# Unread products of the identity ahead of TensorE's waits for the last weight chunks

## What was changed

A helper `busy_work` multiplies the identity with a broadcast identity, 256 columns in float32, into the bank that the following group overwrites. From place 24 of the stream on, `chunk` issues it ahead of the wait: once for a v chunk, twice for an o or q chunk, not for the last o chunk. That makes 1, 2, 2, 1, 2, 1 and 2 products ahead of places 24 to 30. Nothing reads what they write.

```diff
+            def busy_work(dst):
+                pe.matmul(dst[:, 0:2 * P], ident[:], ident[:].unsqueeze(1).to_broadcast([P, 2, P]), start=True, stop=True)
+
-            def chunk(kind, n, quarter=None):
+            def chunk(kind, n, quarter=None, dst=None):
                 at = place(kind, n)
+                if dst is not None and at >= place("v", CHUNKS - 3) and quarter in (None, 0):
+                    for _ in range({"k": 1, "q": 2, "v": 1, "o": 2}[kind]):
+                        busy_work(dst)
                 if at < len(ORDER) - 2:
                     pe.wait_ge(weights_in[at % RING], 16 * (at // RING + 1))
...
                 def project(dst, kind, n):
-                    w = chunk(kind, n).rearrange("p (c j t) -> p c j t", c=DC, j=4)
+                    w = chunk(kind, n, dst=dst if plan is fast else None).rearrange("p (c j t) -> p c j t", c=DC, j=4)
...
                 def by_weights(dst, kind, turned, u, quarter=None):
                     n, j = divmod(u, plan.per_chunk)
-                    w = chunk(kind, n, quarter).rearrange("p (c j t) -> p j c t", c=DC, j=4)
+                    w = chunk(kind, n, quarter, dst if plan is fast and u < plan.units - 1 + (kind == "q") else None).rearrange("p (c j t) -> p j c t", c=DC, j=4)
```

## The computation

```python
x = x + gelu(layernorm(x) @ ((w1.T @ w2.T) * sparse_mask) + b2)
h = rmsnorm(layernorm(x)) * ln_weight             # and x below is layernorm(x) + out
q, k, v = h @ w_q.T, ctx @ w_k.T, ctx @ w_v.T     # 32 heads of 128
out = softmax(q @ k.T + bias, masked) @ v @ w_out.T
x = x + layernorm(x) + out
x = x + (layernorm(x) @ ffn_weight.T + ffn_bias + lora)
```

## Baseline

| what | before |
|---|---|
| median of three runs | 134.26 us |
| the profiled execution | 134.29 us, span 132.5 us on core 3, the slowest |
| spans of cores 0 to 7 | 131.9, 130.7, 130.9, 132.5, 130.6, 132.2, 132.3, 130.6 us |
| busy share: TensorE, VectorE, ScalarE, GpSimd | 77%, 32%, 21%, 10% |
| chain that ended last, by engine | TensorE 47%, DMA 38%, issue 7%, VectorE 4% |
| granted clock of TensorE, 95 to 105 us, cores 0 to 7 | 0.66, 1.00, 0.83, 0.66, 1.00, 0.67, 0.54, 0.66 |
| the same, 105 to 110 us | 0.94, 0.77, 0.96, 1.00, 0.59, 0.97, 0.89, 1.00 |
| the same, 110 to 115 us | 0.72, 0.88, 0.70, 1.00, 0.73, 1.00, 1.00, 1.00 |

### Profiler output for the unedited kernel

How to read it: one execution, slowest core, us unless ns; L and a number is a source line. 1 busy time by engine, 2 the same in 40 slices (tenths; PEclk the granted TensorE clock), 3 DMA queues, 4 the chain that set the end, 5 groups by cost and what they waited for, 6 DMA issues and landing times.

```text
span 132.5 us, 2347 instructions; the slowest of 8 cores (130.6 to 132.5 us)
## 1 busy us (share of the span) xinstructions
PE 101.9 (77%) x978; PEld 61.0 (46%) x978; DVE 41.8 (32%) x119; ACT 27.9 (21%) x69; POOL 13.8 (10%) x30
## 2 busy tenths in 40 slices
PE   0599999999405776969698998886349968778991
PEld 0244543443204414828274947655123927354590
DVE  0400345066940102345353232525002132501152
ACT  0320101052460001021322132321100132132320
POOL 3030000006686000000000000000000000000050
PEclk9999999999995555599999999999975799999998
DMA  3986999999999999999999999999999999999202
GB/s 105 281 251 191 305 320 304 341 349 329 331 326 366 326 356 344 336 339 336 341 336 344 317 341 331 341 329 319 346 324 344 336 341 339 283 254 292 81 0 79
DMA packets 8162, 39.28 MB, mean 296 GB/s; under 512 B 1394, under 2 KB 1778, under 8 KB 4180
## 3 DMA queue, kind: packets, MB, share of 16 engines
q1 hardware_dynamic: 7440, 38.87, 88.9%
q10 hardware_dynamic: 708, 0.22, 0.8%
HBM read 38.82 MB, written 0.26 MB: 295 GB/s over the span
## 4 chain that ended last, share of the span: by engine, by line
PE 47%; DMA 38%; issue 7%; DVE 4%; ACT 1%; DVEq 0%
DMA weights<-chunk 35%; PE bank L581 12%; PE bank L684 8%; PE bank L719 6%; PE bank L574 4%; PE bank L780 3%; DMA w_sb<-w 3%; PE bank L600 3%; PE bank L611 3%; PE bank L606 3%; DVE g_rows L512 2%; PE bank L735 2%; ACT g_turned L383 1%; PE bank L595 1%; PE bank L656 1%
## 5 line engine op out<-in xcount | busy, mean ns | idle before, releaser
L684 PE MATMUL bank<-weights,ctx_tail_sb 128*32 128x128 f32 x512 | 20.2, 302 | 10.1 <-issue 7.7
L684 PEld LDWEIGHTS bank<-weights,ctx_tail_sb 128*32 128x32 f32 x512 | 15.4, 120 | 15.1 <-issue 13.3
L581 PE MATMUL bank<-w_sb 128*128 128x512 f32 x32 | 16.2, 666 | 4.7 <-DMA w_sb<-w 4.7
L719 PE MATMUL bank<-weights,k_turned 128*32 128x512 f32 x64 | 10.8, 732 | 3.1 <-DMA weights<-chunk 3.1
L581 PEld LDWEIGHTS bank<-w_sb 128*128 128x128 f32 x32 | 6.7, 216 | 12.6 <-issue 7.9
L719 PE MATMUL bank<-weights,v_turned 128*32 128x128 f32 (+1 forms) x112 | 9.7, 417 | 3.4 <-DMA weights<-chunk 3.3
L780 PE MATMUL bank<-g_turned,q_turned 128*128 128x128 f32 x64 | 9.8, 302 | 2.1 <-ACT g_turned L383 2.1
L735 PE MATMUL bank<-prob_turned,vo_rows 128*128 128x128 f32 x64 | 11.0, 304 | 0.3 <-ACT vo_rows L392 0.3
L324 POOL TENSOR_TENSOR x_lo<-x_turned,x_hi 128x256 fp32r<-128x256 f32 x2 | 1.5, 736 | 85.0 <-ACT x_hi L416 85.0
L780 PEld LDWEIGHTS bank<-g_turned,q_turned 128*128 128x128 f32 x64 | 8.7, 211 | 3.0 <-ACT g_turned L383 1.8
L735 PEld LDWEIGHTS bank<-prob_turned,vo_rows 128*128 128x128 f32 x64 | 9.1, 209 | 1.8 <-issue 1.2
(11 more groups left out here) (103 smaller groups left out, 105.8 us busy)
## 6 DMA issues: line engine op xcount, KB each, us to landing
weights<-chunk SPq DMA_DIRECT2D x30, 1024.0 KB, 24.7
w_sb<-w SPq DMA_DIRECT2D x4, 512.0 KB, 7.3
weights<-chunk SPq DMA_DIRECT2D x8, 256.0 KB, 23.5
sp_mask<-sparse_mask SPq DMA_DIRECT2D x1, 1024.0 KB, 14.2
ffn_w<-ffn_weight SPq DMA_DIRECT2D x1, 1024.0 KB, 16.8
bias_tail_sb<-bias_tail SPq DMA_DIRECT2D x1, 512.0 KB, 20.6
x_rows<-x SPq DMA_DIRECT2D x1, 256.0 KB, 4.2
out<-gelu_rows SPq DMA_DIRECT2D x2, 128.0 KB, 1.8
```

The lines of the kernel that those rows point to most:

```text
L581: mm = pe.matmul(mix_ps[c][:], w12_sb[:, d, 0, cols(c)], w12_sb[:, d, 1, :], start=d == 0, stop=d == DC - 1)
L684: mm = pe.matmul(dst[group_rows(j), 0:P], ctx_of[:, c, :], w[:, c, j, :], start=c == 0, stop=c == DC - 1)
L719: mm = pe.matmul(dst[group_rows(j), at], rows[:, group_rows(j)], w[:, j, of_axis, :], start=True, stop=True)
```

## Expected

The weight stream and TensorE were taken to bound the kernel in turns. Products of 4.7 us less 3.06 us of waits gave 1.7 us on core 3, and core 6 2.9 us; forecast 136.4 us, between 134.0 and 138.0 us.

## Timing with the edit

The edit cost 2.2% of the run time.

The changed kernel takes 137.70 us (median of four, 136.59 to 138.28) against 135.12 us for the kernel before (median of four beside it; the 134.26 us above is the median of three of these). The ratio is 1.0224, with a 95% interval of 1.0169 to 1.0279: slower by about 3.0 us, clear of the noise, though whether by more than 2% stays open. All ratios here leave out executions in a slower state of the chip that some runs of any kernel fall into (here one of 139.19 us), so that they differ a little from the quotient of the medians. The profiled execution took 136.59 us, the lowest of the four; its slowest core is core 6 with a span of 134.8 us, where before it was core 3 with 132.5 us and core 6 had 132.3 us.

A forecast was written before the change was run, and what follows sets the result against it.

The forecast's parts named there:

- TensorE and the stream take turns: Where the products go: weight stream and TensorE bound the kernel alternately; TensorE waits four times on core 3, 3.06 us in all.
- a product costs 0.43 to 0.50 us: On TensorE, for each of eleven added products of 256 columns; 4.7 to 5.5 us in all.
- the sum: Eleven products' cost, 4.7 us, less a core's waits: 3.06 us on core 3, 1.5 us plus 0.3 us gaps on core 6.
- The two readings behind the price: TensorE groups before: sixteen 512-column products in 16.2 us, 1.0 us each; four 128-column products started 1.04 us before the next group.
- only what fits into a wait for a chunk is free: On TensorE: six of eleven products stand ahead of chunks core 3 waits for; the others push later work into the next wait.
- The allowance of 0.3 us of smaller gaps: On core 6: some 0.3 us of smaller gaps also hide products, beside 1.5 us of waits for the same chunks.
- the forecast 2.9 us: On core 6: how much later it would end, after 1.5 us of waits and some 0.3 us of smaller gaps.
- the clock can be given back: Core 0, half speed in its 2.11 us wait near 108 us: busy work could regain some 1.3 us; cores 3, 5, 6 nothing.
- core 3's 1.7 us: On core 3: the end moves by about 4.7 less 3.06, 1.7 us.
- core 6's span of 135.2 us: Core 6, only 0.2 us behind core 3 in span before, would reach about 135.2 us, 2.9 us later.
- within 2%: Whole kernel's time against before: chance 0.55 for within 2%, 0.40 for slower and 0.05 for faster by over 2%.
- The strongest way to the other side: Products cost only 0.25 us each, all eleven fit core 3's waits, time stays 134.3 us; no chance of its own given.

## Afterwards

### Why the direction was right and the size too small

The main cause: eleven products of 256 columns put 5.7 us of work on TensorE in a stretch in which core 6, the slowest afterwards, had 1.5 us of waits for weight chunks and some 0.3 us of smaller gaps to hide them in, and the rest, 3.9 us, went to the end. On core 6 the time from place 24 of the stream, the first with a product, to TensorE's last instruction grew from 22.56 us with 1.53 us of waits for chunks to 26.45 us with none; less those waits it was 21.03 us, so the products cost 5.42 us net of the smaller gaps, and 5.42 less 1.53 is the growth of 3.89 us. With the same eleven products cut to 32 by 32 elements the kernel took 135.66 us, 0.9989 of the kernel before (0.9932 to 1.0047); with twenty-two full products it took 141.66 us in the one execution that there is, and the stretch 31.19 us.

Point by point:

- Said: TensorE and the stream take turns, and after the last wait TensorE works without a gap to the end. So it was; after the change no wait for a chunk was left on the slowest core from 104 us on, and the share of DMA in the chain that ended last fell from 38% to 21%.
- Said: a product costs 0.43 to 0.50 us, and the sum was done with 0.43 us, 4.7 us in all. This is the term that was mis-sized. Measured from the start of the products to the start of the group behind them on core 6, one alone took 0.53 us and a pair 0.96 or 1.06 us: 5.7 us for the eleven, 0.52 us each, 1.0 us more than the sum had. Only a product added behind others of its place costs 0.43 us, as the kernel with twice as many showed. The two readings behind the price had given 0.50 us (half of the mean of sixteen products of 512 columns) and 0.52 us (four products of 128 columns, 1.04 us up to the start of the next group, which is what counts here); the 0.43 us of the sum comes from neither. The 0.50 us was close by luck: of those sixteen the first eight took 9.18 us and the second eight 7.03 us, 0.88 us each, and half of that is 0.44 us. The Trainium skill, "FP8 and Floating Point Precision", TensorE Precision Notes, has float32 go through the array in four passes; four times 256 columns at 2.4 GHz, if one column goes in at each clock, would be an estimate of 0.43 us. The 0.43 us of each further product agrees; the 0.52 us of the eleven as they were placed is above it.
- Said: only what fits into a wait for a chunk is free, and what is issued elsewhere is pushed into the next wait. This held: with only the five products ahead of chunks that were already there, the time was 0.9938 of before (0.9893 to 0.9983), with none of their 2.6 us (three ones and a pair) at the end. The allowance of 0.3 us of smaller gaps on core 6 was about right too: the group of the o 5 chunk started 1.16 us behind the group ahead of it before (114.13 to 115.29 us), where that of the o 4 chunk started 0.90 us behind its own (106.74 to 107.64 us), and in all 5.7 us of products became 5.42 us net. So the whole difference between the forecast 2.9 us (4.7 less 1.5 less 0.3) and the measured 3.89 us on that core is the price of the products.
- Said: the clock can be given back on cores that lose it in these waits, but the slowest ones lose theirs earlier. Right: from 105 to 115 us the granted clock was 0.66 to 0.83 on cores 0, 1, 2 and 4 before, and 1.00 (2.4 GHz) on all eight after. It paid for the products only on core 4, which had waited most: 26.80 us before, 26.57 us after. Core 6 had lost its clock before place 24 (0.50 from 105 to 106 us) and was at 1.00 from 107 us on, with nothing to regain.
- The steps that failed are thus the price of the products in the sum, 4.7 us where 5.7 us was measured, and the step from the sums of two cores to one forecast. With the measured price the same sum gives 3.9 us for core 6. The forecast of 136.4 us, 2.1 us over 134.26 us, then lay between core 3's 1.7 us and core 6's 2.9 us, although the slowest core alone counts; core 6's span of 135.2 us would have meant 137.0 us, with the 1.8 us by which the time exceeded the span before. And "within 2%" was called likeliest. Measured was 1.0224 (1.0169 to 1.0279), some 3.0 us.
- That core 6 came out at a span of 134.8 us, near the 135.2 us of the sum, is luck: the price was 1.0 us too low, and core 6 came to place 24 1.27 us earlier than in the profile before, 105.47 against 106.74 us, for which the sum had no term. This is also why less than the full 3.89 us shows in the profiled execution. The start of that place differs between cores and executions from 99 to 107 us, ahead of the first product on each core; why is open. Which core is the slowest differs as well: in the four executions after the change it was core 6, 5, 4 and 7, so that cores 3 and 6 of one profile stand for any core that comes late. The base was low, too: over 17 executions beside the experiments the unchanged kernel had a median of 135.43 us.
- The strongest way to the other side, that a product costs 0.25 us and all fit into the waits, did not come true. Only when the products were cut to 32 by 32 did they fit: all eleven then lengthened the work on the core that came last to place 24 by some 0.6 us (22.95 less 1.31 us of waits, against 21.03 us).

### What to carry to other kernels

Work that is put in to fill waits is free only up to the waits of the core that is slowest, so take the sum of the waits on that core, not on a typical one, and the whole cost of the filler, counted until the next group starts (0.52 us a product here, where one more in a row costs 0.43 us). In this kernel the waits for the shared stream also evened out cores that come to it at different times (5.8 us apart at place 24, 1.55 us apart at the end); filler that took up all of the waits took that away (6.0 us apart, and 5.9 us at the end), and the latest core then set the end with its full delay. Look also at where the clock of the slowest core falls: if that is ahead of the filler, as on core 6 here, the filler has no clock to win back.

### What the runs showed of the hardware that was not expected

Short waits were followed by a fall of the clock late in the kernel, on two cores. With products only ahead of three chunks, core 5 waited 1.29 us at another chunk and came back at a granted clock of 0.55 from 118 to 121.84 us (1.93 us for a group that takes 1.08 us), and at 1.00 again behind that. With the five products only, core 6 ran at 1.00 for two pairs of groups behind a wait of 1.34 us, then, behind one of 0.34 us, at half clock in the dense end phase (0.50 from 122 to 126 us), and a pair of groups there went from 0.77 us (119.11 to 119.88) to 1.31 us (121.07 to 122.38). With the 32 by 32 products a wait of 1.09 us on core 2 was not followed by a fall: its clock was 1.00 from 115 to 125 us. What tells these cases apart was not tried. With eleven full products no core lost its clock from 105 to 125 us.
